# Attention front: linear values and their softplus ahead of the angles, means with tokens on the partitions

**Profiler page.** The page is one execution under the profiler, slowest core; times in us unless marked ns, Lnnn a source line. Parts: engine busy times, 40 slices in busy tenths (PEclk is TensorE's granted clock), DMA queues, the critical chain, the costliest instruction groups (busy, mean ns, idle before and its releaser), DMA issues. The chain is left out here.

```text
span 201.2 us, 3097 instructions; the slowest of 8 cores (199.0 to 201.2 us)
## 1 busy us (share of the span) xinstructions
PE 186.9 (93%) x1166; PEld 117.1 (58%) x1173; DVE 114.2 (57%) x323; ACT 76.1 (38%) x118; POOL 38.0 (19%) x59
## 2 busy tenths in 40 slices
PE   7889999987999999699999899998999898999995
PEld 2356554573898995343643354543433556999994
DVE  4648989945634248477668766767210364442234
ACT  2134276342342340397420263636236312424220
POOL 1111789714100002210000013131313020000000
PEclk9999999999999999998888678888888888888888
DMA  4999100000000000000000000000000000000001
GB/s 82 225 314 328 51 3 0 0 0 0 3 0 3 3 0 0 2 0 0 3 0 0 3 0 0 0 5 0 3 0 0 3 0 0 0 0 3 0 0 52
DMA packets 2750, 5.48 MB, mean 27 GB/s; under 512 B 816, under 2 KB 1712, under 8 KB 2480
## 3 DMA queue, kind: packets, MB, share of 16 engines
q1 hardware_dynamic: 2736, 5.29, 9.1%
HBM read 5.02 MB, written 0.26 MB: 26 GB/s over the span
## 5 line engine op out<-in xcount | busy, mean ns | idle before, releaser
L1267 ACT ACTIVATE attn_probs<-attn_ps_b 128x1024 f32<-128x1024 f32 (+1 forms) x24 | 20.7, 881 | 32.9 <-PE attn_ps_b L1097 32.8
L1696 DVE SCALAR_TENSOR_TENSOR x_rows<-moe_ps_y,moe_gate,x_rows 128x128 f32<-128x128 f32 x58 | 16.3, 343 | 28.3 <-PE moe_ps_y L1593 28.3
L1593 PEld LDWEIGHTS moe_ps_y<-experts_in_w,moe_hidden 128*128 128x128 f32 x232 | 30.4, 207 | 1.1
L1593 PE MATMUL moe_ps_y<-experts_in_w,moe_hidden 128*128 128x128 f32 x232 | 30.4, 291 | 0.0
L1369 DVE TENSOR_REDUCE attn_maxima<-attn_ps_a 128x2 f32<-128x768 f32 (+6 forms) x23 | 21.3, 946 | 11.1 <-PE attn_ps_a L1086 11.1
L1627 ACT ACTIVATE moe_hidden<-moe_ps_h 128x1024 f32<-128x1024 f32 x16 | 16.3, 1022 | 28.9 <-PE moe_ps_h L1583 28.9
L1097 PE MATMUL attn_ps_b<-attn_with_max,attn_keys 32*128 32x512 f32 (+3 forms) x128 | 25.0, 559 | 1.3 <-ACT attn_probs L1267 1.3
L1086 PE MATMUL attn_ps_a<-attn_keys,attn_queries 32*128 32x512 f32 (+3 forms) x104 | 22.4, 577 | 0.7 <-DVE attn_with_max L1375 0.7
L1346 POOL TENSOR_SCALAR_AFFINE_SELECT attn_probs<-attn_probs 128x512 f32<-128x512 f32 x16 | 10.0, 638 | 56.1 <-ACT attn_probs L1267 56.1
L1578 PE MATMUL moe_ps_h<-moe_x_high,experts_w_high 128*128 128x512 f32 x32 | 14.6, 455 | 1.0 <-DVE moe_x_high L1701 1.0
L1097 PEld LDWEIGHTS attn_ps_b<-attn_with_max,attn_keys 32*128 32x128 f32 x128 | 10.5, 216 | 5.2 <-issue 3.8
(11 more groups left out here) (265 smaller groups left out, 295.3 us busy)
## 6 DMA issues: line engine op xcount, KB each, us to landing
experts_in_w<-in_w SPq DMA_DIRECT2D x2, 1024.0 KB, 11.8
sums_in_centred<-in_centred_sums SPq DMA_DIRECT2D x1, 512.0 KB, 7.8
mixing_in_w<-in_rwkv_weights SPq DMA_DIRECT2D x1, 416.0 KB, 5.9
attention_in_w<-in_attn_weights SPq DMA_DIRECT2D x1, 384.0 KB, 12.2
mixing_in_w<-in_rwkv_weights SPq DMA_DIRECT2D x1, 320.0 KB, 4.7
attention_in_consts<-in_attn_consts SPq DMA_DIRECT2D x1, 320.0 KB, 12.3
x_rows<-in_x SPq DMA_DIRECT2D x2, 128.0 KB, 2.1
mixing_in_spread<-in_selections SPq DMA_DIRECT2D x1, 256.0 KB, 7.0
```

What stands on the lines that cost most here:

```text
L1267: fn(probs[:, g % BUFFERS, 2 * pair:2 * pair + 2, at:at + width], banks(("scores", n))[:, :, 0:width], ACT.Exp, scale=SCALE).then_inc(exp_ ...
L1593: last = mm(output_of(e, t), hidden[:, e % DEEP, of_hidden], w2[:, (e * HC + k) * C:(e * HC + k + 1) * C], start=(k == 0), stop=(k == HC - 1))
L1696: stt(x[:, cols], output_of(e, t), gate[:, e, t:t + 1], x[:, cols], ALU.mult, ALU.add).then_inc(added, 1)
```

**Starting point.**

| what | value |
|---|---|
| time, median of 3 | 203.21 us (202.54 to 203.43) |
| profiled execution: its own time, span of the slowest core | 203.2 us, 201.2 us |
| spans of the eight cores | 199.0 to 201.2 us |
| busy share PE, DVE, ACT, POOL | 93%, 57%, 38%, 19% |
| attention front in the span: first transposition to the end of the placing | 81.5 to 101.5 us |
| granted TensorE clock, 70 to 88 us | 1.00 |
| granted TensorE clock, 90 to 102 us | 0.81 |

**Computes.**

```python
q = split(x @ Wq); k = split(x @ Wk); v = split(x @ Wv)      # 16 heads of 8
scores_dot = einsum('bihd,bjhd->bhij', q, k) * scale
def _amp_norm(t):
    a = softplus(t)
    return a / sqrt(mean(a * a, axis=-1, keepdims=True) + AMP_EPS)
q_amp, k_amp = _amp_norm(q), _amp_norm(k)
q_phi = pi * tanh(split(x @ Wqp)); k_phi = pi * tanh(split(x @ Wkp))
q_cos, q_sin = q_amp * cos(q_phi), q_amp * sin(q_phi)        # k likewise
scores_phase = (einsum(q_cos, k_cos) + einsum(q_sin, k_sin)) * scale
lam = LAMBDA_MAX * tanh(lambda_raw)                          # per head
attn = softmax(causal(scores_dot + lam * scores_phase))
out = einsum('bhij,bjhd->bihd', attn, v) @ Wo
```

**Change tried.** Linear values are projected first, with zeros between them, and the angles after the means. The size is the sign bit set by an integer OR (it gives -|t| straight from PSUM), so the exponential needs no factor. The squares are the left operand of the means' matmuls, four per side, so that the means come out with tokens on the partitions and 16 heads for each of four token tiles: 64 numbers per partition. ScalarE takes logarithm and exponential once for both sides on these, GpSimd repeats each number 8 times, and TensorE turns them back with the identity. VectorE multiplies the softplus by the inverse (and for Q by lambda) once, and the sine and the cosine by the result. The copies of the linear values move to ScalarE, the squares to VectorE. The experts' phase ahead now preloads the table of exponential and logarithm; the one for tanh and sine is loaded behind the inverse root, and a third load precedes the softmax. The sine is placed before the cosine.

```diff
@@ TensorE
             def mean(s):
                 pe.wait_ge(square_ready, s + 1)
-                mm(ps_mean[s], consts[:, MEAN:MEAN + P], soft[:, s, :], start=True, stop=True).then_inc(mean_done, 1)
+                for t in range(TC):
+                    last = mm(ps_mean[s][:, t * H:(t + 1) * H], soft[:, s, t * P:(t + 1) * P], head_means, start=True, stop=True)
+                last.then_inc(mean_done, 1)
+            def spread_inverse(s):
+                pe.wait_ge(expanded, s + 1)
+                for t in range(TC):
+                    last = mm(ps_mean[s][:, t * P:(t + 1) * P], of_channel[:, s, t * P:(t + 1) * P], ident[:], start=True,
+                              stop=True)
+                last.then_inc(inverse_spread, 1)
...
-            for s, at in enumerate((W_QP, W_KP)):
+            def project_angles(s):
+                at = (W_QP, W_KP)[s]
                 mm(ps_a[:, s, :], w[:, at:at + P], xT[:], start=True, stop=True).then_inc(phase_done, 1)
             for s, at in enumerate((W_Q, W_K)):
                 mm(ps_b[:, s, :], w[:, at:at + P], xT[:], start=True, stop=True).then_inc(linear_done, 1)
+                keep_busy(nc, ps_a[:, 3, :], quiet, 2)
...
-            keep_busy(nc, ps_b[:, 3, :], quiet, 6)
+            keep_busy(nc, ps_a[:, 3, :], quiet, 4)
+            mean(Q)
+            project_angles(Q)
+            mean(K)
+            project_angles(K)
             pe.wait_ge(linear_kept, 2)
             place(K, LIN, (0, 1))
-            pe.wait_ge(exp_of_size_done, 1)
-            keep_busy(nc, ps_b[:, 3, :], quiet, 3)
+            keep_busy(nc, ps_a[:, 3, :], quiet, 1)
+            spread_inverse(Q)
+            spread_inverse(K)
+            pe.wait_ge(tanh_done, 1)
+            keep_busy(nc, ps_a[:, 3, :], quiet, 3)
             pe.wait_ge(tanh_done, 2)
             pe.wait_ge(v_copied, 1)
             place(Q, LIN)
-            pe.wait_ge(log_done, 1)
-            keep_busy(nc, ps_b[:, 3, :], quiet, 3)
-            mean(Q)
-            mean(K)
-            pe.wait_ge(log_mean_done, 1)
-            keep_busy(nc, ps_b[:, 2, :], quiet, 3)
-            pe.wait_ge(log_mean_done, 2)
+            pe.wait_ge(weights_ready, 2)
+            keep_busy(nc, ps_b[:, 2, :], quiet, 2)
             place(K, LIN, (2, 3))
+            place(Q, SIN)
             place(Q, COS)
-            place(Q, SIN)
+            place(K, SIN)
             place(K, COS)
-            place(K, SIN)
@@ ScalarE
+            def exp_of_size(s):
+                act.wait_ge(size_ready, s + 1)
+                fn(soft[:, s, :], soft[:, s, :], ACT.Exp).then_inc(exp_of_size_done, 1)
+                act.wait_ge(exp_of_size_done, s + 1)
+                fn(soft[:, s, :], soft[:, s, :], ACT.Ln, bias=col[:, ONE]).then_inc(log_done, 1)
+            for s in range(2):
+                exp_of_size(s)
+            for s in range(2):
+                act.wait_ge(softplus_ready, s + 1)
+                fn(linear[:, s, :], ps_b[:, s, :], ACT.Copy).then_inc(linear_kept, 1)
+            act.wait_ge(mean_done, 2)
+            fn(inverse[:], ps_b[:, 2:4, 0:TC * H], ACT.Ln, bias=col[:, EPS]).then_inc(log_mean_done, 1)
+            act.wait_ge(log_mean_done, 1)
+            fn(inverse[:], inverse[:], ACT.Exp, scale=-0.5).then_inc(inverse_done, 1)
+            nc.scalar.preload_act_table_set("silu_and_others")
             fn(col[:, TANH_LAMBDA], col[:, LAMBDA_RAW], ACT.Tanh).then_inc(tanh_lambda_ready, 1)
...
                 fn(sine[:, s, :], phase[:, s, :], ACT.Sin, scale=PI).then_inc(sine_done, 1)
-            act.wait_ge(lambda_ready, 1)
-            for s in range(2):
                 act.wait_ge(phase_size_done, s + 1)
-                fn(cosine[:, s, :], cosine[:, s, :], ACT.Sin, scale=-PI, bias=col[:, QUARTER]).then_inc(cosine_done, 1)
-            nc.scalar.preload_act_table_set("natural_log_exp_and_others")
+                fn(cosine[:, s, :], cosine[:, s, :], ACT.Sin, scale=PI, bias=col[:, QUARTER]).then_inc(cosine_done, 1)
...
+            nc.scalar.preload_act_table_set("natural_log_exp_and_others")
             for n in range(NUNITS):
                 exponentials(n)
@@ GpSimd
+            for s in range(2):
+                pool.wait_ge(inverse_done, 1)
+                nc.gpsimd.tensor_copy(of_channel[:, s, :].rearrange("p (n d) -> p n d", d=HD),
+                                      inverse[:, s, :].unsqueeze(2).broadcast_to([P, TC * H, HD])).then_inc(expanded, 1)
@@ VectorE (the new order; the old one is in the listing)
+            for s in range(2):
+                v.wait_ge(linear_done, s + 1)
+                ts(soft[:, s, :].bitcast(I32), ps_b[:, s, :].bitcast(I32), col[:, SIGN].bitcast(I32), None,
+                   ALU.bitwise_or).then_inc(size_ready, 1)
+            for s in range(2):
+                v.wait_ge(log_done, s + 1)
+                stt(amp[:, s, :], ps_b[:, s, :], 0.0, soft[:, s, :], ALU.max, ALU.add).then_inc(softplus_ready, 1)
+                v.wait_ge(softplus_ready, s + 1)
+                tt(soft[:, s, :], amp[:, s, :], amp[:, s, :], ALU.mult).then_inc(square_ready, 1)
...
             for s in range(2):
                 v.wait_ge(tanh_done, s + 1)
-                stt(cosine[:, s, :], phase[:, s, :], -1.0, phase[:, s, :], ALU.mult, ALU.max).then_inc(phase_size_done, 1)
+                ts(cosine[:, s, :].bitcast(I32), phase[:, s, :].bitcast(I32), col[:, SIGN].bitcast(I32), None,
+                   ALU.bitwise_or).then_inc(phase_size_done, 1)
+            v.wait_ge(lambda_ready, 1)
+            v.wait_ge(inverse_spread, 1)
+            stt(amp[:, Q, :], amp[:, Q, :], col[:, LAMBDA], ps_mean[Q], ALU.mult, ALU.mult).then_inc(weights_ready, 1)
+            v.wait_ge(inverse_spread, 2)
+            tt(amp[:, K, :], amp[:, K, :], ps_mean[K], ALU.mult).then_inc(weights_ready, 1)
             for s in range(2):
+                v.wait_ge(weights_ready, s + 1)
+                for one, done in ((sine, sine_done), (cosine, cosine_done)):
+                    v.wait_ge(done, s + 1)
+                    tt(one[:, s, :], one[:, s, :], amp[:, s, :], ALU.mult).then_inc(circle_ready, 1)
@@ the experts' phase ahead, ScalarE
             if following is not None:
-                nc.scalar.preload_act_table_set("silu_and_others")
+                nc.scalar.preload_act_table_set("natural_log_exp_and_others")
```

More of the change, by code:

```diff
@@ L13 @@
 BF16 = mybir.dt.bfloat16
+I32 = mybir.dt.int32
 AX_X = mybir.AxisListType.X
@@ L971, in attention_phase @@
         MEAN, SPREAD, MASK = 0, P, 4 * P
-        LAMBDA_RAW, MINUS_ROW, LAMBDA, ONE, EPS, QUARTER, TANH_LAMBDA = (slice(n, n + 1) for n in range(7))
+        LAMBDA_RAW, MINUS_ROW, LAMBDA, ONE, EPS, QUARTER, TANH_LAMBDA, SIGN = (slice(n, n + 1) for n in range(8))
         v_ones = stacks.v_ones
@@ L985, in attention_phase @@
         o_norm = norm.xn[:].rearrange("p (t c) -> p t c", t=TC)
+        inverse, of_channel = sb("inverse", [P, 2, TC * H]), sb("of_channel", [P, 2, T])
+        head_means = consts[:, MEAN:MEAN + P].rearrange("p (h d) -> p h d", d=HD)[:, :, 0]
         probs = sb("probs", [P, BUFFERS, GH, PT])
@@ L1006, in attention_phase @@
         exp_of_size_done, log_done, softplus_ready = sem("exp_of_size_done"), sem("log_done"), sem("softplus_ready")
-        square_ready, mean_done, log_mean_done, inverse_done = sem("square_ready"), sem("mean_done"), sem("log_mean_done"), sem("inverse_done")
-        weighed, circle_ready = sem("weighed"), sem("circle_ready")
+        square_ready, mean_done, inverse_done, inverse_spread = sem("square_ready"), sem("mean_done"), sem("inverse_done"), sem("inverse_spread")
+        weights_ready, circle_ready = sem("weights_ready"), sem("circle_ready")
         placed, kept_by_act, kept_by_dve = sem("placed"), sem("kept_by_act"), sem("kept_by_dve")
         scored, maxima_taken = sem("scored"), sem("maxima_taken")
+        log_mean_done, expanded = sem("log_mean_done"), sem("expanded")
         cleared, maxima_turned, with_max_ready = sem("cleared"), sem("maxima_turned"), sem("with_max_ready")
@@ L1034, in place @@
                 if n != LIN:
-                    pe.wait_ge(circle_ready, 2 * s + n)
+                    pe.wait_ge(circle_ready, 2 * s + (1 if n == SIN else 2))
                 for g in groups:
@@ L1038, in place @@
                     last = mm(placed_in[s][:, g, :], consts[part, SPREAD + n * P:SPREAD + (n + 1) * P], features[part, s, n, :],
-                              start=(n == LIN), stop=(n == SIN))
-                    if n == SIN:
+                              start=(n == LIN), stop=(n == COS))
+                    if n == COS:
                         last.then_inc(placed, 1)
@@ L1392, in _ @@
             loads.wait(v)
+            nc.vector.memset(col[:, SIGN], -0.0)
             nc.vector.memset(col[:, ONE], 1.0)
@@ L1397, in _ @@
             nc.vector.tensor_copy(xT[:, HT:], ps_x_half[1]).then_inc(xT_ready, 1)
+            for s in range(2):
[7 more added lines that the diff above has]
```

(5 more changed lines are left out.)

**Effect.** Change in run time: -6.0%.

The kernel after took 191.10 us (median of 4, 189.63 to 192.21) against 203.18 us before (median of 4, 202.54 to 203.43): a ratio of 0.940, 95% interval 0.933 to 0.947. The profiled execution took 192.21 us, with core spans of 186.8 to 190.2 us.

The account below looks back on a forecast made before the run. The prediction took one chain through all engines to bound the attention front, TensorE its last stage. Summed estimates ended it at 101.0 to 101.5 us instead of 101.46; gain 0.2 to 0.9, so 202.6 us, range 201.0 to 204.3.

Parts of the forecast that it names:

- stays as it is in that stretch: Attention front, TensorE's last stage: the granted clock of 0.81 was to remain unchanged while the sine and cosine are placed.
- worth up to 0.9 us: Attention front: fewer wide matmuls ahead might leave more of the clock in TensorE's last stage, gaining up to 0.9 us.
- The chain of the front: Attention front, from the queries' projection at 82.65 us: summed estimates put the first angle near 92.3 us, TensorE's end at 101.0 to 101.5.
- the eight VectorE passes: Behind the first angle: two signs, two weights, four products at 0.63 to 0.7 us each, 5.3 us, ending near 97.7.
- the end of the placing: TensorE's last stage in the front: 32 records left at 0.154 us, ending at 101.0 to 101.5 us instead of 101.46.
- the first sine product: VectorE's first product of the sine in the front, predicted to land near 95.8 us, with TensorE's remaining records behind it.
- its 0.2 to 0.9 us: Whole kernel: the predicted gain, with nothing behind the attention front changing.
- way to slower: Front: keys' means wait on TensorE behind the angles, later work shifts 1.5 us, VectorE ends last: 204.7 us; slower 0.22.

**Why the prediction was wrong.**

The prediction was 202.6 us with a range of 201.0 to 204.3; the time was 191.10 us.

**The main cause.** The gain is the granted TensorE clock, not the front. The kernel before projects angles and linear values in one unbroken run of 4.6 us (four wide matmuls and the values), and after it the clock of some or all cores falls from 1.00 to 0.81 near 88 us and stays there to the end of the span. The change takes the angles out of that run and puts zeros between the linear projections, and the fall is gone. The number that shows it: the kernel before with nothing but two multiplications of zeros behind each of its four wide projections took 190.24 us, with a fall in 1 of 11 executions, where the kernel before beside it took 201.69 us, with a fall in 13 of 19. The same zeros put behind the run instead left it whole, and on a second chip that kernel took 204.86 us with a fall in 9 of 9 executions. There the kernel before fell in 10 of 10 and the kernel after in 0 of 4. So a two-line edit of TensorE's program gives what the whole change gives: 190.24 us, where the kernel after took 191.10 and, on the second chip, 190.21.

**The clock: the step that failed.** The prediction said that the clock of 0.81 "stays as it is in that stretch", that fewer wide matmuls might leave more of it, "worth up to 0.9 us", and that nothing behind the front changes. It took the fall for a property of the stretch where it was seen, and priced it there alone. But the trace before had the clock at 1.00 to 88 us and at 0.81 from 89 us to the end: a fall inside the very stage that the change reorders, with half the span behind it. What it costs there: the code from the first score matmul to the end is the same in both kernels and took 97.15 us on core 1 before and 85.29 us after, 11.9 us less. In one execution of the kernel before, cores that kept the clock needed 185.8 to 186.7 us and cores that lost it 199.2 to 200.0 us.

**The chain of the front: right in its sum, in part by luck.** The prediction put the end of the eight VectorE passes near 97.7 us and the end of the placing at 101.0 to 101.5; they ended at 97.46 and 100.92 us on the slowest core. But it let the placing begin near 95.8 us, with the first sine product, and take 0.154 us a record, as at 0.81. The placing began at 96.36 us, because TensorE was not free, and took 0.127 us a record, at 1.00. The two misses nearly cancel. Its ends alone, against 101.46 us, promised at most 0.46 us of gain; the rest of its 0.2 to 0.9 us was the clock's. Core 1 took 21.28 us for the front before and 20.79 us after, which looks like agreement but mixes a front at 0.81 with one at 1.00.

**The front at equal clocks: the sign was missed.** On cores that kept the clock the front (first transposition to first score matmul) takes 19.86 us in the kernel before and 20.79 us in the kernel after, so the change makes it 0.93 us longer. The prediction compared a new chain with an old end that the fallen clock had already stretched: the 36 records of the placing took 5.54 us before at 0.81, and take 4.56 us there at 1.00, as in the kernel after. This is the cost that the kernel pays for keeping the clock: whole spans of undisturbed cores are 186.95 us after and 186.2 us before (medians of one job). Where it sits is shown by two edits of the kernel after that both leave out the zeros behind the linear projections. With the angles where the change has them the front takes 20.79 us on the cores that kept the clock, as with the zeros; with the angles projected ahead of the values it takes 19.76 us. So the zeros cost the front nothing, and the place of the angle projections costs 1.03 us. That is the prediction's way to slower, the keys' means waiting on TensorE behind the angles, which it named as a risk, at 1.5 us; but TensorE, and not the eight VectorE passes, ends last. With the angles behind the means the table load for tanh starts 8.42 us after the first projection instead of 8.00 (82.17 to 90.59 us on core 1 of the kernel after, 81.81 to 89.81 us where the angles are ahead). The other 0.6 us come on TensorE: when VectorE has the last weight (softplus times inverse) ready, at 94.83 us, TensorE still places the linear queries and multiplies two zeros, and begins the placing at 96.13 us, 1.30 us later; with the angles ahead that gap is 0.70 us.

**What stays open.** What it is in the run that brings the fall is not shown. Length alone is not it: from 50 to 76 us core 1 of the kernel before had TensorE busy without a gap, in the experts' stage, and its clock was 1.00. The wide products there are declared float32r and follow each other every 0.23 us, the projections of the attention are plain float32 and take 0.43 us each. The zeros between the projections also shift the linear projections and the values against ScalarE and VectorE, which the zeros behind the run do not, and the two kernels ran on different chips. The kernel after with the long run restored fell in 3 of 10 executions, beside 13 of 19 of the kernel before, and the kernel after itself in 0 of 8, none of them beside those; whether the restored run brings the fall back, and whether the new order on ScalarE and VectorE makes it rarer, cannot be said from these counts.

**What to carry to other kernels.**

Before summing durations, read the granted clock slice by slice to the end of the span: if it falls inside the stage to be changed and does not come back, everything behind that stage is part of the change's price. An unbroken run of wide float32 matmuls on all cores can cost more than its own length: here the order that breaks it up cost 0.9 us and saved nearly 12, and zeros between the old projections saved as much. Try the small edit that leaves all else as it is before a reordering gets the credit. Compare fronts at the same clock, on cores that kept it, before a reordering is called shorter.

**What the runs showed of the hardware that was not expected.**

The clock falls by pairs of cores: 2 and 3, 4 and 5, or 6 and 7 fell together, in some executions one pair and in others two or three, and the other pair of the same four cores could keep 1.00; where single cores are on record, cores 0 and 1 fell only in the first profiled execution, with all the others. On one chip the pair differed from execution to execution; on another it was nearly always 4 to 7. The fall to 0.81 lasted over 110 us, to the end of the span. The Trainium skill, TensorE: Matmul & The Clock Gate, section Seeing it yourself, describes a peak-current limiter that takes a whole die to 13/16 of the clock and holds it while the load lasts; 13/16 is 0.8125, and the level and the holding agree with 0.81 here, while the measured unit is the pair and not the die, so the measurement decides. That it is the current which trips it is the statement of the Trainium skill; no run here measured a current.

Some cores also had a clock of 0.50, the 1.2 GHz level, for some us. Without the zeros behind the linear projections TensorE idled for 1.1 us between 84 and 88 us on all eight cores; on cores 0, 3 and 7 the clock was then 0.50 from 90 to 96 us, which made their front 24.0 us long instead of 20.8, and that kernel took 194.35 us (median of 6). In the kernel after, all eight cores idled for some 1.5 us between 108 and 112 us; the clock of core 4 averaged 0.51 from 112 to 118 us (span 190.2 us), that of core 5 0.79, and the other six kept 1.00 (core 1: span 187.1 us). In the kernel after with the long run restored, six of eight cores were at 0.50 for some 3 us between about 91 and 95 us, on core 5 after TensorE had counted as idle for only 0.1 us from 83 to 91 us. So idle time went ahead of some of these stretches, but it was not enough for one on most cores, and no run here shows what brings them. With the zeros between the linear projections TensorE idled for 0.24 us from 84 to 88 us, and no core of two profiled executions was at 0.50 in the front.

VectorE set the sign bit by an integer OR in 0.97 us for two tiles of 128x512 from SBUF, 0.49 each, where the maximum of a value and its negative had taken 0.69 each.
